# Fill of a Mamba, attention and mixture-of-experts pipeline: first x in the setup, zeroing and late weights after it, separate banks, splits on DVE, half scans from PSUM

## The diff under test

The loads of the first x stand at the head of the setup's loads; seven weights that the second image's step and later ones need, and the store of zeros, move behind the setup. Three memsets of 128-partition stacks (`q_stack`, `dt_rows`, `u_rows`) move from DVE's setup to the head of its pipeline block, and the `k_stack` memset writes two bf16 ones as one f32. In the two steps without `b` (images 0 and 1): the front products use banks 0, 4, 6, 0 and 4 and drop the waits between them; softplus sum, u and the four split subtractions are DVE's and no longer GpSimd's; and DVE multiplies u by B in its PSUM bank and scans 512 tokens at a time straight from there, with the carry taken from the last column of the first half.

```diff
-        LOADS = 21
+        LOADS, LATE_LOADS = 16, 7
+                load(xs[0:C, :], xr[0, :, :])
+                load(xs[C:2 * C, 1:T], xr[0, :, 0:T - 1])
...
-                load(w_out[:, :], W_out[:, :])
-                load(w_v[0:C, :], w_attn[:, 2 * C:3 * C])
-                load(w_o[:, :], w_proj[:, :])
...
-                dve.memset(k_stack[64:P, :, :], 1.0).then_inc(dve_setup, 1)
+                dve.memset(k_stack[64:P, :, :].bitcast(F32), TWO_BF16_ONES).then_inc(dve_setup, 1)
...
-                dve.memset(q_stack[64:P, :, :], 0.0).then_inc(zeros_set, 1)
-                dve.memset(dt_rows[96:P, :, :], 0.0).then_inc(zeros_set, 1)
-                dve.memset(u_rows[96:P, :, :], 0.0).then_inc(zeros_set, 1)
...
+        def front_bank(kind, b):
+            return 0 if b else {"conv": 0, "z": 4, "dt": 6, "b": 0, "c": 4}[kind]
...
                     beside = (
                         (5, p, gate_scan), (9, c, convolved), (7, c, gated), (11, p, channel_statistics),
-                        (13, p, group_variance), (17, p, group_scale), (22, p, gate_group_norm),
-                        (24, b, take_values), (26, p, centre_first), (29, p, lambda: variance(0, p)),
-                        (41, p, qk_less_high))
+                        (13, p, group_variance), (17, p, group_scale),
+                        (17, c and not b, lambda: add_softplus(dve, c)), (17, c and not b, lambda: make_u(dve, c)),
+                        (18, c and not b, lambda: less_high(dve, c, 0)),
+                        (19, c and not b, lambda: less_high(dve, c, 1)),
+                        (20, c and not b, lambda: less_mid(dve, c, 0)), (22, p, gate_group_norm),
+                        (24, b, take_values), (26, p, centre_first), (26, c and not b, lambda: less_mid(dve, c, 1)),
+                        (29, p, lambda: variance(0, p)), (41, p, qk_less_high))
...
+                    def scan_half(k2):
+                        k, h = k2 // 2, k2 % 2
+                        dve.wait_ge(decayed.sem, decayed.at(c, k2 + 1))
+                        dve.wait_ge(driven.sem, driven.at(c, k2 + 1))
+                        if h == 0 and k >= 2:
+                            dve.wait_ge(read_out.sem, read_out.at(c, k - 1))
+                        if h:
+                            dve.wait_ge(scanned.sem, scanned.at(c, k2))
+                        dve.tensor_tensor_scan(state[:, k % 2, halves(h)], decay[:, k % 2, halves(h)],
+                                               bank_of(("u", k2)), state[:, k % 2, BANK - 1:BANK] if h else 0.0,
+                                               ALU.mult, ALU.add).then_inc(scanned.sem, 1)
+                    def drive_in_bank(k2):
+                        dve.wait_ge(u_rep.sem, u_rep.at(c, k2 + 1))
+                        dve.tensor_tensor(bank_of(("u", k2)), bank_of(("u", k2)), b_rep[:, halves(k2 % 2)],
+                                          ALU.mult).then_inc(driven.sem, 1)
...
                     def gate_projection(h):
-                        pe.wait_ge(silu_parts.sem, silu_parts.at(c, 2))
-                        project(w_z[:, :], xs, 0, h).then_inc(z_ps.sem, 1)
+                        if b:
+                            pe.wait_ge(silu_parts.sem, silu_parts.at(c, 2))
+                        release(front_bank("z", b) + h)
+                        project(w_z[:, :], xs, front_bank("z", b), h).then_inc(z_ps.sem, 1)
```

More of the change, by code:

```diff
@@ L1 @@
+import struct
 from contextlib import ExitStack
@@ L16 @@
 LN_EPS = 1e-5
+TWO_BF16_ONES = struct.unpack("f", struct.pack("I", 0x3F803F80))[0]
 class Batch:
@@ L190, in mamba_attention_moe @@
         zeros_out = ctx.enter_context(nc.semaphore("zeros_out"))
-        LOADS = 21
+        LOADS, LATE_LOADS = 16, 7
+        late_weights_in = ctx.enter_context(nc.semaphore("late_weights_in"))
         a_spread_ready = ctx.enter_context(nc.semaphore("a_spread_ready"))
@@ L216, in _ @@
                 load(w_qk_by_head, w_attn[:, 0:2 * C])
-                load(w_v[0:C, :], w_attn[:, 2 * C:3 * C])
-                load(w_o[:, :], w_proj[:, :])
[L219 to L222, removed]
                 assert setup_dmas[0] == LOADS
-                sp.wait_ge(zeros_set, 1)
-                sp.dma_start(zeros_dram[:, :, :], q_stack[64:67, 0:QUAD, :]).then_inc(zeros_out, 16)
             @block.vector
@@ L359, in mamba_attention_moe @@
         RING = (0, 1, 5, 6, 7)
-        x_in = signal("x_in", 32)
+        x_in = signal("x_in", 32, base=-32)
         residual_in = signal("residual_in", 16)
@@ L421, in mamba_attention_moe @@
         driven = signal("driven", UNITS)
-        scanned = signal("scanned", NJ)
+        scanned = signal("scanned", UNITS)
         skipped = signal("skipped", 1)
@@ L514, in bank_read, with add_softplus, make_u, less_high @@
             kind, n = user
-            return {"early": (row_maxed, p), "dt": (decayed, c), "u": (driven, c), "scores": (exped, b), "heads": (attn_ready, b),
+            return {"early": (row_maxed, p), "dt": (decayed, c), "u": (driven, c) if b else (scanned, c), "scores": (exped, b), "heads": (attn_ready, b),
                     "attn_t": (attn_t_copied, f), "proj": (t2_ready, f), "xn_t": (xnt_copied[1], f),
                     "router": (gate_centred, f), "expert": (weighted, f), "out_t": (x_out_copied, f)}[kind] + (n + 1,)
+        def add_softplus(engine, c):
+            engine.wait_ge(softplus_steps.sem, softplus_steps.at(c, 3))
+            engine.wait_ge(relued.sem, relued.at(c, 1))
+            engine.tensor_tensor(dt, relu, softplus_a, ALU.add).then_inc(dt_ready.sem, 1)
+        def make_u(engine, c):
+            engine.wait_ge(dt_ready.sem, dt_ready.at(c, 1))
+            engine.tensor_tensor(u, dt, xc[:, :], ALU.mult).then_inc(u_ready.sem, 1)
+        def less_high(engine, c, n):
+            engine.wait_ge(high_parts.sem, high_parts.at(c, n + 1))
+            engine.tensor_tensor(rest[:, n, :], (dt, u)[n], part[3 * n], ALU.subtract)\
+                .then_inc(rests.sem, 1)
+        def less_mid(engine, c, n):
+            engine.wait_ge(mid_parts.sem, mid_parts.at(c, n + 1))
+            engine.tensor_tensor(part[3 * n + 2], rest[:, n, :], part[3 * n + 1], ALU.subtract)\
+                .then_inc(low_parts.sem, 1)
         def scale(engine, n, batch):
@@ L537, in program @@
                             hold(sp, "sp")
-                        sp.dma_start(xs[0:C, :], xr[a.number, :, :]).then_inc(x_in.sem, 16)
-                        sp.dma_start(xs[C:2 * C, 1:T], xr[a.number, :, 0:T - 1]).then_inc(x_in.sem, 16)
+                        if not a.is_first:
+                            sp.dma_start(xs[0:C, :], xr[a.number, :, :]).then_inc(x_in.sem, 16)
+                            sp.dma_start(xs[C:2 * C, 1:T], xr[a.number, :, 0:T - 1]).then_inc(x_in.sem, 16)
                     if f:
@@ L602, in program, with load_late @@
                         sp.dma_start(outr[f.number, :, :], x_out).then_inc(out_stored.sem, 16)
+                def load_late(dst, src):
+                    sp.dma_start(dst, src).then_inc(late_weights_in, 16)
+                load_late(w_out[:, :], W_out[:, :])
+                load_late(w_v[0:C, :], w_attn[:, 2 * C:3 * C])
+                load_late(w_o[:, :], w_proj[:, :])
+                load_late(w_router[0:C, :], router_w[:, :])
+                load_late(w_router[C:C + 1, :], router_b.rearrange("(a e) -> a e", a=1))
+                load_late(w_expert[0:C, :, :], expert_w.rearrange("e d c -> d e c"))
+                load_late(w_expert[C:C + 1, :, :], expert_b.rearrange("(a e) c -> a e c", a=1))
+                sp.wait_ge(zeros_set, 1)
+                sp.dma_start(zeros_dram[:, :, :], q_stack[64:67, 0:QUAD, :]).then_inc(zeros_out, 16)
                 pipeline(sp, program)
@@ L630, in add_residual @@
                         pool.tensor_tensor(x1, x1, residual[:, :], ALU.add).then_inc(x1_ready.sem, 1)
[L632 to L649, removed]
                     def normalise_first():
@@ L658, in qk_less_mid @@
                         pool.tensor_tensor(qk_part[2], rest_qk, qk_part[1], ALU.subtract).then_inc(qk_low.sem, 1)
[L660 to L663, removed]
+                    for batch, work in ((p, gate_y), (p, group_inverse_root),
+                                        (c and b, lambda: add_softplus(pool, c)), (c and b, lambda: make_u(pool, c)),
+                                        (p, add_residual), (c and b, lambda: less_high(pool, c, 0)),
+                                        (c and b, lambda: less_high(pool, c, 1)), (p, normalise_first),
+                                        (c and b, lambda: less_mid(pool, c, 0)),
+                                        (c and b, lambda: less_mid(pool, c, 1)), (p, qk_less_mid)):
                         if batch:
@@ L671, in program @@
                         if c:
-                            pool.wait_ge(scanned.sem, scanned.at(c, k + 1))
+                            pool.wait_ge(scanned.sem, scanned.at(c, NH * (k + 1)))
```

(62 more changed lines are left out.)

## The program it belongs to

```python
xh, z = jnp.split(x @ W_in, 2, axis=-1)
xh = silu(causal_conv_k2(xh, conv_w, conv_b))          # 128 channels
x_dbl = xh @ W_x                                        # dt_low, B, C (16 states)
dt = softplus(dt_low @ W_dt + b_dt)
h_t = exp(dt_t * A) * h_(t-1) + dt_t * B_t * x_t        # 128 channels x 16 states
y = ((h_t . C_t) + xh * D) * silu(z)
x = silu(group_norm(y @ W_out)) + x
t = x + attention(layernorm(x))
t = t + top2_experts(layernorm(t))
```

## Baseline

| What | Value |
|---|---|
| Time, median of 3 | 1510.98 us (1506.77 to 1511.43) |
| The profiled execution: own time, span | 1508.97 us, 1507.2 us |
| PE, DVE, ACT, POOL busy | 73%, 78%, 47%, 34% |
| Mean granted TensorE clock | 0.859 |
| Gate product starts after a wait of 2.21 us for ACT's second read of banks 0 and 1 | 37.64 us |
| B product starts after a wait of 2.21 us for ACT's relu | 50.38 us |
| GpSimd adds the softplus parts, first image (2.34 us) | 56.97 us |
| ACT copies C, then begins the high part of dt | 58.25 us, 59.35 us |
| First and last of the 24 row transfers issued, first image | 60.48 us, 75.6 us |
| First drive of the scan, first image | 77.84 us |
| Last scan of the first and of the second image ends | 151.1 us, 272.9 us |

### One profiled run, no edit

How to read it: one execution, slowest core, us unless ns; L and a number is a source line. 1 busy time by engine, 2 the same in 40 slices (tenths; PEclk the granted TensorE clock), 3 DMA queues, 4 the chain that set the end, 5 groups by cost and what they waited for, 6 DMA issues and landing times.

```text
span 1507.2 us, 17524 instructions
## 1 busy us (share of the span) xinstructions
PE 1104.8 (73%) x6288; PEld 457.5 (30%) x6388; DVE 1169.3 (78%) x1383; ACT 702.7 (47%) x1298; POOL 513.2 (34%) x272
## 2 busy tenths in 40 slices
PE   1345354677887898779977898788867987896894
PEld 0111111232333333323333333333333333442442
DVE  5099369799678887988798888888899889359345
ACT  0332532236833664446643674376436641560560
POOL 2344454254425433433343433443254331000000
PEclk9665856778997899979997999799989998799796
DMA  1200160030123013211122013301230120020000
GB/s 28 52 11 1 35 127 0 14 77 3 33 61 77 4 33 68 55 26 33 44 53 52 1 33 71 75 3 33 53 77 3 33 53 21 18 59 21 3 15 7
DMA packets 25965, 55.28 MB, mean 37 GB/s; under 512 B 8582, under 2 KB 8970, under 8 KB 23499
## 3 DMA queue, kind: packets, MB, share of 16 engines
q1 hardware_dynamic: 25878, 54.15, 15.7%
HBM read 28.54 MB, written 13.00 MB: 28 GB/s over the span
## 4 chain that ended last, share of the span: by engine, by line
PE 34%; DVE 29%; issue 10%; ACT 4%; POOL 4%; another core or an unknown queue 1%; DMA 0%; DVEq 0%; POOLq 0%; ACTq 0%; SPq 0%
DVE row_max L944 12%; PE ps L1368 7%; DVE state L995 7%; PE ps L1237 5%; PE ps L1353 5%; PE ps L1142 4%; PE ps L1286 3%; POOL read L676 2%; DVE drive L1004 2%; PE ps L1162 2%; ACT probs L819 2%; PE ps L1153 2%; PE ps L1147 2%; PE ps L1337 2%; PE ps L1356 1%
## 5 line engine op out<-in xcount | busy, mean ns | idle before, releaser
L676 POOL TENSOR_TENSOR read<-state,c_rep 128x1024 f32<-128x1024 f32 x128 | 305.3, 2385 | 428.4 <-DVE state L995 424.9
L819 ACT ACTIVATE probs<-ps 128x512 f32<-128x512 f32 (+3 forms) x768 | 326.9, 496 | 116.8 <-PE ps L1356 85.1
L944 DVE TENSOR_REDUCE row_max<-ps 128x1 f32<-128x640 f32 (+7 forms) x352 | 332.8, 986 | 52.3 <-PE ps L1241 50.4
L995 DVE TENSOR_TENSOR_SCAN state<-decay,drive 128x1024 f32<-128x1024 f32 x128 | 351.3, 2744 | 1.8 <-POOL read L676 1.1
L1237 PE MATMUL ps<-k_stack,q_stack 128*128 128x512 bf16 (+3 forms) x672 | 199.3, 375 | 87.6 <-DVE row_max L944 84.2
L780 ACT ACTIVATE decay<-ps,a_scale 128x512 f32<-128x512 f32 x256 | 174.8, 695 | 164.3 <-DVE state L995 91.2
L1004 DVE TENSOR_TENSOR drive<-ps,b_rep 128x512 f32<-128x512 f32 x256 | 170.9, 678 | 88.6 <-PE ps L1286 88.0
L1353 PE MATMUL ps<-q_stack,k_stack 128*128 128x512 bf16 (+3 forms) x727 | 201.7, 344 | 26.3 <-DMA q_stack<-max_parts_dram 17.8
L1286 PE MATMUL ps<-dt_rows,pick 128*128 128x512 bf16 x229 | 106.3, 464 | 94.4 <-DVE drive L1004 68.1
L1368 PE MATMUL ps<-probs,v_aug 128*32 128x512 f32 (+3 forms) x1536 | 172.2, 522 | 4.4 <-ACT acc_sb L808 1.7
L1353 PEld LDWEIGHTS ps<-q_stack,k_stack 128*128 128x128 bf16 x768 | 76.3, 102 | 225.3 <-ACT probs L819 92.5
(11 more groups left out here) (178 smaller groups left out, 1256.9 us busy)
## 6 DMA issues: line engine op xcount, KB each, us to landing
q_stack<-q_parts_dram SPq DMA_DIRECT2D x48, 192.0 KB
k_stack<-k_parts_dram SPq DMA_DIRECT2D x48, 192.0 KB
dt_rows<-read SPq DMA_DIRECT2D x96, 64.0 KB, 2.0
u_rows<-read SPq DMA_DIRECT2D x96, 64.0 KB, 2.0
k_parts_dram<-read SPq DMA_DIRECT2D x40, 128.0 KB, 2.4
q_parts_dram<-read SPq DMA_DIRECT2D x24, 128.0 KB, 2.2
xs<-in_x SPq DMA_DIRECT2D x8, 256.0 KB, 3.7
residual<-in_x SPq DMA_DIRECT2D x8, 256.0 KB, 9.3
```

The source lines that it names most:

```text
L676: pool.tensor_tensor(read[:, k % (2 * NG), :], state[:, k % 2, :], c_rep[:, :], ALU.mult)\
L819: act.activation(probs[:, e % (2 * QUAD), 0:w], bank_of(("scores", e))[:, 0:w], ACT.Exp, scale=SCALE).then_inc(exped.sem, 1)
L944: dve.tensor_reduce(row_max[:, i, h0:h0 + nh], scores[:, :, 0:P * (i + 1)], AX.X, ALU.max, negate=True).then_inc(row_maxed.sem, 1)
L995: dve.tensor_tensor_scan(state[:, k % 2, :], decay[:, k % 2, :], drive[:, k % 3, :], 0.0, ALU.mult, ALU.add).then_inc(scanned.sem, 1)
```

## Expected

Before 273 us a serial chain of setup and first front, then DVE's scans in two steps, were taken to bound the kernel: -20 - 19 + 4.5 = -34.5 us, thus 1476.5 us, range 1465 to 1489.

## On the chip

The edit saved 2.5% of the run time.

The changed kernel takes 1471.87 us (median of 4 runs, 1467.12 to 1472.51) against 1509.64 us for the kernel before (its median with a fourth run added): 0.975 of the time before, 95% interval 0.9733 to 0.9767, that is 37.8 us less. The profiled execution took 1472.47 us, its span is 1470.7 us, 36.5 us under the span before.

What follows compares the result with a forecast made beforehand.

Steps and rivals of the forecast that it cites:

- Setup and first front: Start to first drive of image 0: weight work 10 us earlier, no wait for x 5 us; first drive about 20 us earlier.
- The moved zeroing: Setup memsets moved to DVE's pipeline block: about 8 us, said to fit on DVE before the gate needs it.
- Scans: Scans of the first two images: 0.6 us won per chunk times 16, 9.5 us in each step, 19 in all.
- The mechanism: Scans of the first two images: a scan reading PSUM was expected to escape the slowing by GpSimd's 2.35 us product.
- The mis-sized term: Chunk of two units in the first two images' scans: unit 0.69 + 1.2 us and two own waits, chunk 4.0 us.
- costs 1.2: Full scan of the kernel before: GpSimd's 2.35 us beside it was said to cost 1.2 us per chunk.
- half speed: Half scans from SBUF: the first, overlapping GpSimd for about 1.6 us, was expected to take about 2.0 us instead of 1.22.
- Second front: Second image's front: DVE's splits ahead of the group norm's gating wait for ACT's casts and delay it about 4.5 us.
- What is won passes to the end whole: Later steps keep their form, so what is won or lost before 273 us should reach the end whole.
- The strongest way to the other side: PSUM scan slowed by GpSimd as before: chunk 5.15 us, 18.5 us lost there, kernel 1514 us; chance of slower 0.03.

## Looking back

### Why the prediction was right

The time was forecast at 1476.5 us, in a range of 1465 to 1489 us, and came out at 1471.87 us. The main cause of the 37.8 us: in the steps of the first two images DVE bounds the time (it was busy for 71.9 of the 73.3 us of the first image's scans). A scan with both inputs in SBUF stands still while a product that GpSimd has begun before it runs, here the state times C, and one whose drive lies in PSUM does not. The two scan stretches are 22.7 us shorter, and with full scans from SBUF put back alone the kernel took 1493.88 us, 22.0 us more (20.0 by spans). The second cause is the serial start, 19.9 us to the first drive: with the old setup put back alone the kernel took 1483.2 us, 13.1 us more by spans. The second image's front gave 5.8 us back.

- **Setup and first front, 20 us forecast, 19.9 us measured.** The steps were that zeroing, not loads, holds back the weight work (23.50 us before, 13.26 us after), that x need not be waited for (5.6 us before, none after), and that products in banks of their own and a sum on DVE save the rest. With the old setup the first drive came at 71.71 us, so setup and x make 13.8 us. The other 6.1 us are 5.0 of the banks and 1.1 of the softplus sum on DVE; `u` and the split subtractions won nothing, as 17.4 us pass from the issue of the first row transfer to the first drive with them on either engine.
- **The moved zeroing was said to fit on DVE before the gate needs it. It did not.** The tanh that the gate reads ended at 23.90 us and the last memset at 25.53 us: 1.6 us lost.
- **Scans, 9.5 us forecast in each of two steps; 10.9 and 11.8 us measured.** The mechanism held: beside GpSimd's 2.35 us the half scan from PSUM takes 1.22 us. The mis-sized term was the chunk of 1024 tokens, 4.0 us forecast and 3.87 us measured, for 4.57 before: a unit of 512 tokens was put at 0.69 + 1.2 us and two own waits, and units start 1.91 to 1.96 us apart. (By its own terms, 0.57 us times 16, the forecast was 9.1 us; 9.5 is rounded up.) What was not foreseen is the second image's start: before the change GpSimd's first product there took 4.10 us beside a scan, DVE waited 1.1 us for it, and its next scan took 4.32 us. That fell away.
- **How GpSimd slows a scan was left open** ("costs 1.2"), and half speed, guessed once the two traces were known, was wrong. With half scans from SBUF the scan beside GpSimd took 2.83 us for 1.22, the whole overlap but 0.14 us, and the kernel 1518.95 us where 1495 to 1499 was expected. In the kernel before, the drives kept DVE busy when GpSimd's product began (82.50 us), and the scan began 0.96 us later (83.46 us): it met 1.39 us of the product and lost 1.26. The page "SBUF — State Buffer" of the Trainium skill says under "Who interferes with whom" that a DVE instruction with two SBUF inputs contends with a GpSimd instruction that reads SBUF. The same page of the Trainium skill says under "Summary: rules for kernel authors" that the second one to issue fully blocks until the first finishes. The traces agree: the half scan that began second lost 1.61 us of an overlap of 1.75, and where a scan was first, in the second image of the kernel before, GpSimd's product lost 1.75 us of 1.95 (4.10 us for 2.35).
- **What the change leaves.** With full scans from SBUF and GpSimd's product cut to 8 columns in these two steps a chunk takes 3.38 us (1455.92 us, one run). Halves from PSUM take 3.87 us, so 0.5 of the 1.2 us that GpSimd's product cost per chunk is not won; the form in halves has a second scan instruction, a carry and waits on DVE's own results (how the 0.5 us divides among them was not measured).
- **Second front, 4.5 us given back forecast, 5.8 us measured.** The group norm's gating began 4.7 us later, counted from the last scan, as said; with GpSimd idle it then ran in 1.21 us, where it had taken 2.28. What was missed is the last split, put ahead of the variance: it waits for an ACT cast that is itself queued behind the delayed norm, and adds 2.4 us more. So 4.7 - 1.1 + 2.4 us, less 0.2 behind them, make the 5.8. With the softplus sum, `u` and the subtractions of the second image alone put back on GpSimd this front took 45.55 us for 52.82, and the kernel 1462.48 us.
- **"What is won passes to the end whole"** held: all later steps took 1234.3 us before and 1234.6 us after.

The strongest way to the other side, a scan from PSUM slowed like one from SBUF (5.15 us a chunk, 1514 us), did not occur: 32 first halves took 1.22 us each. Its price was too low, as half scans from SBUF gave 5.46 us a chunk. Not tried: the zeroing placed behind the gate, and a full scan across two adjacent PSUM banks.

### What to carry to other kernels

Where DVE and GpSimd work side by side, look at where the inputs of DVE's instructions lie: moving one of two from SBUF to PSUM took a scan out of GpSimd's way. Where that cannot be done, let DVE work with an input in PSUM come first once GpSimd has begun (a drive kept its 0.66 us there): behind two drives a full scan lost 1.2 us per product, behind one drive a half scan lost 1.6. A helper's work moved to an engine whose queue is in order must be placed behind what is already critical there: the sum, `u` and the subtractions on an idle DVE won 1.1 us for the first image, all of it by the sum, and cost 7.3 us in the second, where a norm stood behind them.

### What the runs showed of the hardware

- A scan of 128x1024 f32 takes DVE 2.28 us and of 128x512 1.22 us, from SBUF or from PSUM alike; with its start value read from memory 1.28 us.
- Of a scan and a GpSimd product that both read two inputs from SBUF, the one that began second lost nearly the whole overlap: the scan 1.61 of 1.75 us (halves from SBUF) and 2.04 of 2.17 us (4.32 for 2.28, second image before), GpSimd's product 1.75 of 1.95 us (4.10 for 2.35, same place). The one that began first kept its time.
- The 64x1024 gating of the group norm, with two SBUF inputs as well, took 2.27 us behind the start of a GpSimd product and 1.21 us with GpSimd idle.
- A memset of the same bytes as bf16 took 6.88 us (64x8192) and as f32 3.47 us (64x4096). The page "VectorE: DVE Perf Modes" of the Trainium skill, under "Zero memsets can be issued as uint32 (trn2)", says that a memset costs one cycle per element whatever the type; the halving agrees, and here it was had for a value other than zero, two bf16 ones written as one f32.
